# Turning queries and keys by projecting with standing weights, two token blocks at a time

## The chip, the cores and the metric

The kernel runs on one core of a Trainium2 chip. Five engines work beside each other, each through its own list of instructions in order: TensorE (PE: matmuls, and PEld, its weight loads), VectorE (DVE), ScalarE (ACT), GpSimd (POOL) and SyncE (SP, which issues DMAs). They meet through semaphores: an instruction can wait until a counter has reached a value. The metric is device time in microseconds, the median of several runs.

## What is computed

One layer on x of 32 sequences of 32 tokens, 512 wide (1024 tokens): cross attention to a context of 257 rows per sequence, then *retention*, then a feed-forward block, each on the normed x and added to it. The change lies in retention:

```python
Q = split_heads(x @ Wq); K = split_heads(x @ Wk); V = split_heads(x @ Wv)
G = jax.nn.swish(x @ Wg + bg)
scores = jnp.einsum('bhtd,bhsd->bhts', Q, K) / scale
ret = jnp.einsum('bhts,bhsd->bhtd', scores * Dmask[None], V)
ln = (ret - mu) / jnp.sqrt(var + LN_EPS) * ln_gamma + ln_beta
return ln * G @ Wo + bo
```

with 16 heads of 32. The feed-forward block is a BitLinear pair 512 to 2048 to 512 with a Gelu between: activations rounded to 8 bits per token, ternary weights.

## The kernel before, in words

First comes cross attention, sequence by sequence (to about 482 us), then its output product (`project_output`), then the **tail**: the 1024 tokens go through retention and feed-forward in T = 8 tiles of 128 tokens (t = 0 to 7). The tail is written out by hand, one list per engine, in functions of the same names on each: `first_tail`, `second_tail`, and `tail(t)`, lines 741 to 804 on PE, 1068 to 1106 on ACT, 1633 to 1686 on DVE; PE, ACT and DVE loop over t = 3 to 6. `tail(t)` works on three tiles at once: retention of tile t, gating and output of tile t-1, the hidden row of tile t-2 (down product) and of t-1 (up product).

A product of fp32 values (`product`, line 241) splits both sides into a high and a low fp32r part and runs three matmuls for each of 4 chunks of 512, so 12 matmuls. For a tile the normed tokens `tn` are turned (`turn_tokens`, L607), copied as `tT` high by ACT and low by DVE. Then `project_tokens(t, n)` (L610) forms Q, K, V and G: `tT` stands as weights, the weight matrix moves with 512 columns, and tokens come out as rows. Q and K must stand head dimension first for the scores, so ACT copies them (`keep_projected`, L1028) and PE turns them back, 8 fp32 transposes (`turn_queries_keys`, L633), and ACT copies those again (`keep_queries_keys`, L1034).

Then `retention_scores` (L645), `decay_scores` on DVE (L1573), `retain` (L658), ACT's `keep_retained` (L1066), `turn_retained` (L667), and on DVE `scale_retained` (its first step is r_stats, L1463) and `gate_retained` (L1610). The next `tail` goes on with `turn_gated` (L673), ACT `gated_high` and DVE `gated_low` (L1623, gT_low), `project_gated` (product with Wo), DVE `add_retained` (L1630), `measure_normed` and `quantise_tokens` (to `yq`, L1550), an SP transpose DMA `yqT<-yq` (`turn_quantised`, L372), `feed_up` (up product in quarters of 512, L698), `bias_hidden` (L1557), ACT's Gelu (L1039), `measure_part` (L1580), `scale_hidden`, ACT's `round_hidden` (L1044), `limit_hidden` (to `hq`, L1594), SP transposes `hqT<-hq` (L361), `feed_down` (L737), `add_forward` (L1617) and the store.

PSUM has 8 banks. V uses bank 3 (`QKVG_BANK`), which is also the third quarter's of the up product (`UP_BANK`) and the third of the scores (`S_BANK`):

```python
QKVG_BANK = (0, 1, 3, 2)
S_BANK = (5, 6, 3, 1)
UP_BANK = (5, 6, 3, 4)
if n == 2 and ffn:
    pe.wait_ge(h_biased, 4 * (t - 2) + 3)
```

so V of tile t waits until DVE has read the third hidden quarter of tile t-2.

Of the kernel before, what the change touches and what calls it, by code (L numbers as in the profile page):

```python
# [22 lines left out]
ALU = mybir.AluOpType  # L23
# [29 lines left out]
def build_block(nc, x, ctx_t, last_t, mask, ident, decay,  # L53
                w_xq, w_xk, w_xv, w_xo, w_q, w_k, w_v, w_g, w_o, w_1, w_2,
                b_xq, b_xk, b_xv, b_xo, b_g, b_o, gamma, beta, b_1, b_2, last_values, out):
    with ExitStack() as stack:
# [216 lines left out]
        QKVG_BANK = (0, 1, 3, 2)  # L273
# [112 lines left out]
        def _(pe):  # L386
# [215 lines left out]
            def turn_tokens(t):  # L602
                pe.wait_ge(t_scaled, t + 1)
                if tokens_bank(t) == 2 and later(t):
                    pe.wait_ge(gates_biased, t)
                for c in range(C):
                    last = pe.transpose(bank[tokens_bank(t)][:, c * P:(c + 1) * P], tn[:, c * P:(c + 1) * P], idf[:, :])  # L607
                last.then_inc(t_turned, 1)

            def project_tokens(t, n, ffn=True):  # L610

                if isinstance(t, int) and t == 0:
                    pe.wait_ge(*((weights_low, 2), (weights_low, 3), (placed_low, 1), (placed_low, 2))[n])
                    if n < 2:
                        pe.wait_ge(o_added, T - 1 + n)
                if n == 0:
                    pe.wait_ge(tT_low, t + 1)
                    if ffn:
                        pe.wait_ge(yT_kept, 1)
                if n == 1 and later(t):  # L620
                    pe.wait_ge(s_decayed, 4 * t)
                if n == 2 and ffn:
                    pe.wait_ge(h_biased, 4 * (t - 2) + 3)
                if n == 3 and later(t):
                    pe.wait_ge(gT_low, t)
                product(pe, bank[QKVG_BANK[n]][:, :], lambda i, c: tT[i][:, c, :],
                        lambda j, c: wt["qkvg"[n]][j][:, c, :]).then_inc(t_projected, 1)
# [1164 lines left out]
```

## Time and profile before

| what | value |
|---|---|
| median of 3 runs | 719.85 us (718.88 to 720.29) |
| the profiled execution: its time, its span | 719.65 us, 717.9 us |
| PE busy | 701.8 us, 98% |
| DVE, ACT, POOL busy | 52%, 46%, 17% |
| the chain that ended last | PE 93%, DVE 5% |

The span is from the first to the last instruction on the core. Busy time of PE counts matmuls that overlap once; a matmul's own duration (0.39 us for 512 columns) is longer than the distance to the next, as they are pipelined.

### The profile page before, as it was taken

To read this page: it belongs to the slowest core of one execution; us is meant where nothing else is said; L and a number is where in the kernel's file an instruction comes from. 1 tells how busy PE (TensorE), PEld (TensorE's weight loads), DVE (VectorE), ACT (ScalarE), POOL (GpSimd) and SP (SyncE) were. 2 spreads that over 40 slices of the span, in tenths; PEclk is the share of its full clock that TensorE was granted. 3 is DMA by queue.
4 is the path that set the end of the run, shared out by engine and by line. 5 is a ranking of instruction groups with operands and counts; after the bars stand their busy time and mean duration, and the time that the engine had idled before them with its cause. 6 is when DMAs were issued, how large, how long until landed. Compare 5 with 4: busy or idle time off the path is not lost.

```text
span 717.9 us, 16782 instructions
## 1 busy us (share of the span) xinstructions
PE 701.8 (98%) x6633; PEld 542.5 (76%) x6648; DVE 370.7 (52%) x1094; ACT 328.1 (46%) x647; POOL 122.3 (17%) x192
## 2 busy tenths in 40 slices
PE   9999999999999999999999999999999999999986
PEld 8787877877877877877877877877766766766743
DVE  6637225225225225225225223268379797888785
ACT  4425555555344444444444434554324433442443
POOL 0115010010210110110110000002242234324120
PEclk9999999999999999999999999999999999999999
DMA  9313352252131231231221131416001102102101
GB/s 317 98 38 125 122 181 94 95 180 92 35 122 33 94 122 33 93 122 33 94 64 33 35 122 63 154 42 233 2 1 37 42 12 52 44 7 51 45 1 44
DMA packets 49439, 57.51 MB, mean 80 GB/s; under 512 B 17888, under 2 KB 38624, under 8 KB 48128
## 3 DMA queue, kind: packets, MB, share of 16 engines
q1 hardware_dynamic: 44992, 39.27, 18.0%
q0 software_dynamic: 3328, 16.78, 6.3%
q10 hardware_dynamic: 1088, 1.05, 0.4%
q8 instruction: 19, 0.31, 0.2%
q14 instruction: 12, 0.10, 0.1%
HBM read 51.12 MB, written 2.16 MB: 74 GB/s over the span
## 4 chain that ended last, share of the span: by engine, by line
PE 93%; DVE 5%; issue 2%; ACT 1%; POOL 0%; DVEq 0%
PE bank L244 67%; PE bank L520 4%; PE bank L698 3%; PE bank L534 3%; PE bank L511 3%; PE bank L737 2%; PE bank L398 2%; PE bank L411 2%; PE bank L658 1%; PE bank L645 1%; PE bank L633 1%; DVE s_sb L1573 1%; DVE h_max L1580 1%; PE bank L457 1%; DVE h_sb L1557 1%
## 5 line engine op out<-in xcount | busy, mean ns | idle before, releaser
L1410 DVE TENSOR_TENSOR o_sb<-last_part,bank 128x128 f32<-128x128 f32 x32 | 9.2, 288 | 195.0 <-PE bank L534 195.0
L244 PE MATMUL bank<-ctx_high,wk_high 128*128 128x512 f32 x240 | 96.5, 402 | 0.0
L244 PE MATMUL bank<-wv_high,ctx_high 128*128 128x512 f32 x240 | 96.3, 401 | 0.0
L244 PE MATMUL bank<-ctx_high,wk_low 128*128 128x512 f32 x240 | 93.7, 390 | 0.0
L244 PE MATMUL bank<-wv_high,ctx_low 128*128 128x512 f32 x240 | 93.6, 390 | 0.0
L244 PE MATMUL bank<-wv_low,ctx_high 128*128 128x512 f32 x240 | 93.6, 390 | 0.0
L244 PE MATMUL bank<-ctx_low,wk_high 128*128 128x512 f32 x240 | 93.5, 389 | 0.0
L911 ACT ACTIVATE probs<-probs,nmax 128x257 f32<-128x257 f32 x128 | 63.7, 500 | 42.5 <-DVE nmax L1390 42.5
L917 ACT ACTIVATE vals<-bank 128x512 f32<-128x512 f32 x60 | 35.9, 598 | 89.3 <-PE bank L244 89.3
L906 ACT ACTIVATE kT<-bank,bxk 128x512 f32<-128x512 f32 x60 | 41.5, 691 | 70.1 <-PE bank L244 70.1
L244 PEld LDWEIGHTS bank<-ctx_high,wk_high 128*128 128x128 f32 x240 | 45.1, 188 | 14.8 <-issue 6.5
L244 PEld LDWEIGHTS bank<-wv_high,ctx_high 128*128 128x128 f32 x240 | 45.1, 188 | 14.6 <-issue 6.2
L244 PEld LDWEIGHTS bank<-ctx_high,wk_low 128*128 128x128 f32 x240 | 45.0, 188 | 9.7
L244 PEld LDWEIGHTS bank<-wv_high,ctx_low 128*128 128x128 f32 x240 | 45.1, 188 | 9.5
L244 PEld LDWEIGHTS bank<-wv_low,ctx_high 128*128 128x128 f32 x240 | 45.2, 188 | 8.5
L244 PEld LDWEIGHTS bank<-ctx_low,wk_high 128*128 128x128 f32 x240 | 45.1, 188 | 8.4
L1390 DVE CUSTOM_DVE_ANT_0 probs<-bank,mbias 128x257 f32<-128x257 f32 x128 | 47.6, 423 | 5.6 <-issue 5.6
L1187 POOL DMA_DIRECT2D stage<-in_w x16 | 11.2, 698 | 153.8 <-ACT stage L951 97.4
L1334 DVE TENSOR_TENSOR ctx_low<-raw,ctx_high 128x1024 fp32r<-128x1024 f32 x30 | 36.8, 1226 | 1.0
L1175 POOL COPY kT<-lastK 128x4 f32<-128x4 f32 (+1 forms) x32 | 6.3, 197 | 179.9 <-PE bank L511 162.0
L922 ACT ACTIVATE pT<-bank 128x512 f32<-128x512 f32 x64 | 34.7, 596 | 2.9 <-PE bank L520 2.9
L520 PE MATMUL bank<-idf,probs 128*128 128x128 f32 x256 | 33.1, 272 | 0.0
(237 smaller groups left out, 1369.4 us busy)
## 6 DMA issues: line engine op xcount, KB each, us to landing
stage<-in_w POOLq DMA_DIRECT2D x16, 1024.0 KB, 6.0
raw<-in_ctx_t SPq DMA_DIRECT2D x30, 512.0 KB, 4.0
X<-in_x SPq DMA_DIRECT2D x4, 512.0 KB, 9.3
v_last<-last_values SPq DMA_DIRECT2D x32, 64.0 KB
out<-X SPq DMA_DIRECT2D x8, 256.0 KB, 2.3
stage<-in_w_xk SPq DMA_DIRECT2D x4, 256.0 KB, 4.6
first_raw<-in_ctx_t ACTq DMA_DIRECT2D x4, 256.0 KB, 5.8
stage<-in_w_xv SPq DMA_DIRECT2D x1, 1024.0 KB, 9.3
```

The source lines that it names most:

```text
L244: last = pe.matmul(to, left(i, c), right(j, c), start=(c == 0 and i + j == 0), stop=(c == C - 1 and i == 1))
L398: last = pe.matmul(bank[m][:, :], wk[i][:, c, m * P:(m + 1) * P], ctxs[0][j][:, c, :, :].rearrange("p b k -> p (b k)"), start=(c == 0 and ...
L511: last = pe.matmul(bank[4 + g][S * place:S * (place + 1), 0:KEYS], qs[par][rows, g, :], kT[rows, g, par, :], start=True, stop=True)
L520: last = pe.transpose(bank[4 + half][:, g * P:(g + 1) * P], probs[:, g, half * P:(half + 1) * P], idf[:, :])
L534: last = pe.matmul(bank[3][DH * j:DH * (j + 1), g * DH:(g + 1) * DH], pT[:, half, g, j * S:(j + 1) * S], vals[:, par, half, h * DH:(h + 1) ...
L698: last = pe.matmul(bank[UP_BANK[n]][:, :], yqT[:, c, :], w1q[:, c, n * 512:(n + 1) * 512], start=(c == 0), stop=(c == C - 1))
L906: act.activation(kT[:, m, :, 0:KEYS_MOST], bank[m % 3][:, :].rearrange("p (b k) -> p b k", b=2), ACT.Identity, bias=bxk[:, m:m + 1]).then_ ...
L911: act.activation(probs[:, g, :], probs[:, g, :], ACT.Exp, bias=nmax[:, g:g + 1], scale=-1.0, accum_out=rowsum[:, g:g + 1]).then_inc(exps_r ...
L917: act.activation(vals[:, which, half, :], bank[VALUES_BANK[n]][:, :], ACT.Copy).then_inc(values_kept, 1)
L922: act.activation(pT[:, half, :, :], bank[4 + half][:, :].rearrange("p (g n) -> p g n", g=C), ACT.Copy).then_inc(probs_kept, 1)
L1334: dve.tensor_tensor(low, raw[:, :, :], high.bitcast(F32), ALU.subtract).then_inc(context_split, 1)
L1390: dve.tensor_tensor_reduce(out=probs[:, g, :], in0=bank[4 + g][:, 0:KEYS], in1=mbias[:, :], scale=-SCALE, scalar=BIG, op0=ALU.add, op1=ALU ...
```

## The change

Q and K are computed for two tiles at a time (k = 0 to 3) and come out head dimension first: chunks of the weight matrix stand, and the turned tokens of both tiles move, 256 columns a matmul. `project_queries_keys(k, n, half)` does half of Q (n = 0) or K (n = 1), 24 matmuls into one bank; the 8 transposes per tile and two of the copies go. `tT`, `tqT` and `tkT` hold two tiles; tokens are normed two tiles ahead; `tail` is split into `even_tail`, `odd_tail` and `last_tail`, with new orders and no loops; V is followed at once by the scores in an even tail, and stands first in an odd one. Tiles in on-chip memory are placed anew: `gT` and `hq` over `s_sb`, `rT_sb` over `y_sb`, `r_sb` over one of two `tn`. `decay_scores` waits for the transposes of `hq`. The core of the diff (indentation shortened):

```diff
-tn, rT_sb = sb("tn", [D], F32, R + 40 * K), sb("rT_sb", [C, P], F32, R + 40 * K)
-tT = pair("tT", [C, P], R + 42 * K)
-q_sb, k_sb = sb("q_sb", [D], F32, R + 46 * K), sb("k_sb", [D], F32, U + 8 * K)
-tqT, tkT = sb("tqT", [C, P], F32, U + 10 * K), sb("tkT", [C, P], F32, U + 12 * K)
-gT = pair("gT", [C, P], U + 10 * K)
+tT = pair("tT", [C, 2, P], R + 40 * K)
+tqT, tkT = sb("tqT", [C, 2, P], F32, R + 56 * K), sb("tkT", [C, 2, P], F32, U + 8 * K)
+y_sb, rT_sb = sb("y_sb", [D], F32, U + 12 * K), sb("rT_sb", [C, P], F32, U + 12 * K)
 v_sb = sb("v_sb", [D], F32, U + 14 * K)
 z_sb, th_sb = sb("z_sb", [D], F32, U + 64 * K), sb("th_sb", [D], F32, U + 66 * K)
-s_sb = sb("s_sb", [HG, C, P], F32, U + 68 * K)
-r_sb, y_sb = sb("r_sb", [D], F32, U + 76 * K), sb("y_sb", [D], F32, U + 78 * K)
-tqT_second, tkT_second = sb("tqT_second", [C, P], F32, R + 48 * K), sb("tkT_second", [C, P], F32, R + 50 * K)
-h_sb, hq = sb("h_sb", [FF], F32, R + 48 * K), sb("hq", [FF], BF16, R + 56 * K)
-hqT = sb("hqT", [FC, P], BF16, R + 60 * K)
+s_sb, gT = sb("s_sb", [HG, C, P], F32, U + 68 * K), pair("gT", [C, P], U + 68 * K)
+hq = sb("hq", [FF], BF16, U + 72 * K)
+r_sb, tn = sb("r_sb", [D], F32, U + 76 * K), [sb(f"tn{i}", [D], F32, U + 76 * K + 2 * K * i) for i in range(2)]
+h_sb, hqT = sb("h_sb", [FF], F32, R + 48 * K), sb("hqT", [FC, P], BF16, R + 60 * K)
...
+TOKENS_BANK = (2, 3, 1, 0, 0, 2, 0, 2)
+def tokens_row(t):
+    return tn[0 if t == 0 else 1 - t % 2]
...
-QKVG_BANK = (0, 1, 3, 2)
+V_BANK, G_BANK = 3, 2
+def queries_keys_bank(k, n, half):
+    return {(1, 0, 1): 7, (1, 1, 0): 2}.get((k, n, half), half)
 S_BANK = (5, 6, 3, 1)
 UP_BANK = (5, 6, 3, 4)
...
     def turn_tokens(t):
         pe.wait_ge(t_scaled, t + 1)
...
+        if TOKENS_BANK[t] == 2 and t:
+            pe.wait_ge(gates_biased, t - 1)
+        for c in range(C):
+            last = pe.transpose(bank[TOKENS_BANK[t]][:, c * P:(c + 1) * P], tokens_row(t)[:, c * P:(c + 1) * P], idf[:, :])
+        last.then_inc(t_turned, 1)
+    def project_queries_keys(k, n, half):
+        if half == 0:
+            pe.wait_ge(*((weights_low, 3) if n else (tT_low, 2 * k + 2)))
+        if k == 0 and n == 0:
+            pe.wait_ge(o_added, T - 1 + half)
+            pe.wait_ge(weights_low, 2)
+        if n == 1:
+            pe.wait_ge(qk_kept, 4 * k + 1 + half)
+        weight = wt["qk"[n]]
+        for m in (2 * half, 2 * half + 1):
+            last = product(pe, bank[queries_keys_bank(k, n, half)][:, m % 2 * 2 * P:(m % 2 + 1) * 2 * P], lambda i, c: weight[i][:, c, m * P:(m + 1) * P],
+                           lambda j, c: tT[j][:, c, :, :].rearrange("p b n -> p (b n)"))
+        last.then_inc(qk_projected, 1)
+    def project_tokens(t, to, w, signal):
+        product(pe, bank[to][:, :], lambda i, c: tT[i][:, c, t % 2, :],
+                lambda j, c: w[j][:, c, :]).then_inc(signal, 1)
+    def project_v(t):
+        if t == 0:
+            pe.wait_ge(placed_low, 1)
+        if t >= 2:
+            pe.wait_ge(h_biased, 4 * (t - 2) + 3)
+        project_tokens(t, V_BANK, wt["v"], v_projected)
+    def project_g(t):
+        if t == 0:
+            pe.wait_ge(placed_low, 2)
+        else:
             pe.wait_ge(gates_biased, t)
...
+        project_tokens(t, G_BANK, wt["g"], g_projected)
     def retention_scores(t):
...
+        pe.wait_ge(qk_kept, 4 * (t // 2) + 4)
+        pe.wait_ge(v_kept, t + 1)
         for g in range(C):
             for j in range(HG):
                 rows = slice(DH * j, DH * (j + 1))
...
+                last = pe.matmul(bank[S_BANK[j]][:, g * P:(g + 1) * P], tkT[rows, g, t % 2, :], tqT[rows, g, t % 2, :],
                                  start=True, stop=True)
                 if g == C - 1:
                     last.then_inc(s_ready, 1)
...
     def first_tail():
...
+        for n in range(2):
+            for half in range(2):
+                project_queries_keys(0, n, half)
+        project_v(0)
         retention_scores(0)
...
+        project_g(0)
         retain(0)
...
+    def second_tail():
+        project_v(1)
         turn_retained(0)
...
+        project_g(1)
+        turn_gated(0, 0)
+        turn_tokens(2)
+        project_gated(0, 4, False)
+        turn_tokens(3)
+        pe.wait_ge(tT_low, 3)
         retention_scores(1)
...
+        project_queries_keys(1, 0, 0)
+        project_queries_keys(1, 0, 1)
+        pe.wait_ge(qk_kept, 5)
+        turn_quantised(0)
+        pe.wait_ge(gates_biased, 2)
+        project_queries_keys(1, 1, 0)
         retain(1)
...
+        feed_up(0, (0,))
+        pe.wait_ge(qk_kept, 6)
         turn_retained(1)
...
+        feed_up(0, range(1, 4))
+    def even_tail(t):
+        pe.wait_ge(qk_kept, 2 * t + 3)
+        turn_gated(t - 1, 2)
+        project_queries_keys(t // 2, 1, 1)
         project_gated(t - 1, 4)
...
+        project_v(t)
         retention_scores(t)
...
+        project_g(t)
+        feed_down(t - 2)
+        pe.wait_ge(s_decayed, 4 * t + 1)
+        feed_up(t - 1, (0,))
         retain(t)
...
+        feed_up(t - 1, (1,))
+        turn_retained(t, t - 1)
+        feed_up(t - 1, (2, 3))
+    def odd_tail(t):
+        project_v(t)
+        turn_gated(t - 1, 0)
+        project_g(t)
+        project_gated(t - 1, 4)
+        retention_scores(t)
+        feed_down(t - 2)
+        turn_tokens(t + 1)
+        pe.wait_ge(s_decayed, 4 * t + 1)
+        feed_up(t - 1, (0,))
+        retain(t)
+        turn_tokens(t + 2)
+        feed_up(t - 1, (1,))
+        turn_retained(t, t - 1)
+        feed_up(t - 1, (2,))
+        project_queries_keys((t + 1) // 2, 0, 0)
+        feed_up(t - 1, (3,))
+        project_queries_keys((t + 1) // 2, 0, 1)
+        project_queries_keys((t + 1) // 2, 1, 0)
+    def last_tail(t):
+        project_v(t)
+        turn_gated(t - 1, 0)
+        project_g(t)
+        project_gated(t - 1, 4)
+        retention_scores(t)
+        feed_down(t - 2, range(FC // 2))
+        turn_quantised(t - 1)
+        retain(t)
+        feed_up(t - 1, (0,))
+        turn_retained(t, 0, 1)
+        feed_up(t - 1, (1, 2, 3))
     turn_tokens(0)
     project_output(T - 2)
     pe.wait_ge(OT_kept, B)
+    turn_tokens(1)
     project_output(T - 1)
     first_tail()
     second_tail()
...
+    for t in (2, 4):
+        even_tail(t)
+        odd_tail(t + 1)
+    even_tail(T - 2)
+    last_tail(T - 1)
...
+    def keep_queries_keys(k, n, half):
+        if k == 0 and n == 0 and half == 0:
+            act.wait_ge(weights_low, 3)
+        act.wait_ge(qk_projected, 4 * k + 2 * n + half + 1)
+        act.activation((tqT, tkT)[n][:, 2 * half:2 * half + 2, :, :].rearrange("p m b n -> p (m b n)"),
+                       bank[queries_keys_bank(k, n, half)][:, :],
+                       ACT.Copy).then_inc(qk_kept, 1)
+    def keep_v(t):
+        act.wait_ge(v_projected, t + 1)
+        act.activation(v_sb[:, :], bank[V_BANK][:, :], ACT.Copy).then_inc(v_kept, 1)
...
+    def even_tail(t):
         for n in range(4):
             activate_hidden(t - 2, n)
...
+        gated_high(t - 1, 2)
+        keep_queries_keys(t // 2, 1, 1)
         round_hidden(t - 2, 0)
         round_hidden(t - 2, 1)
...
+        keep_v(t)
+        gate_tanh(t)
+        keep_retained(t)
+    def odd_tail(t, more=True):
+        for n in range(4):
+            activate_hidden(t - 2, n)
+        keep_v(t)
+        gated_high(t - 1, 0)
+        round_hidden(t - 2, 0)
+        round_hidden(t - 2, 1)
         gate_tanh(t)
         if more:
             tokens_high(t + 1)
...
+        else:
             keep_quantised(t - 1)
         keep_retained(t)
+        if more:
+            tokens_high(t + 2)
+            keep_queries_keys((t + 1) // 2, 0, 0)
+            keep_queries_keys((t + 1) // 2, 0, 1)
+            keep_queries_keys((t + 1) // 2, 1, 0)
...
     def scale_tokens(t):
         dve.wait_ge(t_rstd, t + 1)
-        dve.tensor_scalar(tn[:, :], tile(t), t_norm[1][:, 0, 0:1], t_norm[3][:, 0:1],
+        if t:
+            dve.wait_ge(t_turned, max(t - 1, 1))
+        dve.tensor_scalar(tokens_row(t)[:, :], tile(t), t_norm[1][:, 0, 0:1], t_norm[3][:, 0:1],
...
     def decay_scores(t):
         for j in range(HG):
             dve.wait_ge(s_ready, 4 * t + j + 1)
+            if t >= 2 and j >= 2:
+                dve.wait_ge(hT_landed[j - 2], 16 * (t - 1))
             dve.tensor_tensor(s_sb[:, j, :, :], bank[S_BANK[j]][:, :].rearrange("p (c n) -> p c n", c=C),
                               dec[:, j, :, :], ALU.mult).then_inc(s_decayed, 1)
...
     def first_tail():
...
+        measure_tokens(2)
+        scale_tokens(2)
+        decay_scores(0)
         gate(0)
...
         finish_gate(0)
     def second_tail():
+        measure_tokens(3)
         scale_retained(0)
         gate_retained(0)
...
+        gated_low(0, 0)
+        tokens_low(2)
+        scale_tokens(3)
+        gate(1)
+        tokens_low(3)
         add_retained(0, 4)
         measure_normed(0)
...
         quantise_tokens(0)
+        decay_scores(1)
         finish_gate(1)
...
+    def tail(t):
+        odd, more = t % 2, t < T - 1
         scale_retained(t - 1)
         bias_hidden(t - 2, 0)
         gate_retained(t - 1)
...
         measure_part(t - 2, 0, 2)
         measure_part(t - 2, 1, 2)
         scale_hidden(t - 2, 2, 2 * (t - 2) + 2, h_quant)
...
+        gated_low(t - 1, 0 if odd else 2)
+        if t + 2 < T:
+            measure_tokens(t + 2)
         limit_hidden(t - 2, 0)
         limit_hidden(t - 2, 1)
+        if t + 2 < T:
+            scale_tokens(t + 2)
         add_retained(t - 1, 4)
         measure_normed(t - 1)
...
         quantise_tokens(t - 1)
...
+        if odd:
+            gate(t)
         decay_scores(t)
+        if not odd:
+            gate(t)
         if more:
             add_forward(t - 2)
         finish_gate(t)
...
+        if odd and more:
             tokens_low(t + 1)
+            tokens_low(t + 2)
```

## Rows read from the trace of the kernel before

**Rows 1.** Busy time by stretch: us, then each engine's busy time (and instructions), PEclk.
```profile
493.64:530.00 36.36, 35.00 (x276) 28.41 (x276) 22.49 (x38) 11.38 (x18) 9.55 (x14) 1.00 0.08 30
...
566.79:591.96 25.17, 24.85 (x175) 18.10 (x177) 21.18 (x43) 9.76 (x16) 8.60 (x10) 1.00 0.17 37
```

**Rows 2.** The chain of waits through one tile: start, us, engine, line.
```profile
591.96 5.50 PE bank L244 x24
597.46 0.87 PE bank L633 x8
...
601.09 1.10 PE bank L645 x32
602.36 3.40 PE bank L737 x15
...
607.06 1.01 PE bank L658 x32
...
609.50 1.73 PE bank L698 x8
611.23 5.47 PE bank L244 x24
```

**Rows 3.** Timeline of DVE: r_stats of tiles 2, 4, 6 and 7.
```profile
559.17 0.70 DVE L1463 BATCH_NORM_STATS2 r_stats<-bank 128x6 f32<-128x512 f32 x1 [0.93 <-PE bank L667]
...
609.54 0.70 DVE L1463 BATCH_NORM_STATS2 r_stats<-bank 128x6 f32<-128x512 f32 x1 [0.80 <-PE bank L667]
...
659.89 0.70 DVE L1463 BATCH_NORM_STATS2 r_stats<-bank 128x6 f32<-128x512 f32 x1 [0.80 <-PE bank L667]
...
683.90 0.69 DVE L1463 BATCH_NORM_STATS2 r_stats<-bank 128x6 f32<-128x512 f32 x1
```

**Rows 4.** Timeline of DVE: steps of one tile, and add_retained of the last tail.
```profile
597.60 0.69 DVE L1630 TENSOR_TENSOR X<-X,bank 128x512 f32 x1 [1.96 <-PE bank L244]
...
602.04 1.37 DVE L1550 TENSOR_SCALAR yq<-y_sb 128x512 bf16<-128x512 f32 x1
...
612.59 2.06 DVE L1557 SCALAR_TENSOR_TENSOR h_sb<-bank,y_quant,row_b 128x512 f32<-128x512 f32 x3
614.57 2.33 DVE L1580 TENSOR_REDUCE h_max<-h_sb 128x1 f32<-128x1024 f32 x2
...
673.01 0.69 DVE L1630 TENSOR_TENSOR X<-X,bank 128x512 f32<-128x512 f32 x1 [1.86 <-PE bank L244]
```

**Rows 5.** Timeline of ACT: a copy out of PSUM, and three Gelus.
```profile
591.56 0.60 ACT L1028 ACTIVATE k_sb<-bank 128x512 f32<-128x512 f32 x1 [0.92 <-PE bank L244]
...
613.37 1.95 ACT L1039 ACTIVATE h_sb<-h_sb 128x512 f32<-128x512 f32 x3 [0.69 <-DVE h_sb L1557]
```

**Rows 6.** DMA: one issue on SP's queue; all transposes, median us to landing.
```profile
603.49 1.20 SPq L372 DMA_TRANSPOSE yqT<-yq  x1
```
```profile
hqT<-hq SPq DMA_TRANSPOSE x12, 3.2
yqT<-yq SPq DMA_TRANSPOSE x5, 2.4
```

**Rows 7.** PE: bf16 transposes; fp32 matmuls of 32 columns, and their weight loads (ns).
```profile
697.75 0.62 PE L707 MATMUL bank<-idb,hq 128*128 128x128 bf16 x8 [0.46 <-DVE hq L1594]
```
```profile
42.98 3.66 PE L451 MATMUL bank<-lastT,stage 128*128 128x32 f32 x32
```
```profile
L451 PEld LDWEIGHTS bank<-lastT,stage x32: 190/192/192, 42.9 to 46.3; 128*128 128x128 f32 x32
```

**Rows 8.** Busy time and PEclk of short stretches; PE's wait ahead of the last products.
```profile
542.00:544.00 2.00, 0.79 (x4) 0.32 (x2) 1.86 (x7) 0.78 (x1) 0.00 (x0) 1.00 0.00 0
...
709.00:710.00 1.00, 1.00 (x7) 0.52 (x6) 0.00 (x0) 0.23 (x1) 0.00 (x0) 0.52 0.00 0
...
712.00:713.00 1.00, 1.00 (x5) 0.36 (x4) 0.00 (x0) 0.00 (x0) 0.00 (x0) 0.77 0.54 207
```
```profile
707.23 1.25 PE L719 MATMUL bank<-idb,hq 128*128 128x128 bf16 x12 [1.51 <-DVE hq L1720]
```

More of the change, by code:

```diff
@@ L603, in turn_tokens @@
                 pe.wait_ge(t_scaled, t + 1)
-                if tokens_bank(t) == 2 and later(t):
-                    pe.wait_ge(gates_biased, t)
[L606 to L627, printed above, removed]
@@ L644, in retention_scores @@
                         rows = slice(DH * j, DH * (j + 1))
-                        last = pe.matmul(bank[S_BANK[j]][:, g * P:(g + 1) * P], keys[rows, g, :], queries[rows, g, :],
+                        last = pe.matmul(bank[S_BANK[j]][:, g * P:(g + 1) * P], tkT[rows, g, t % 2, :], tqT[rows, g, t % 2, :],
                                          start=True, stop=True)
@@ L668, in turn_retained, with turn_gated @@
                 last.then_inc(r_turned, 1)
-            def turn_gated(t):
+            def turn_gated(t, to):
                 pe.wait_ge(r_gated, t + 1)
                 for c in range(C):
-                    last = pe.transpose(bank[2][:, c * P:(c + 1) * P], r_sb[:, c * P:(c + 1) * P], idf[:, :])
+                    last = pe.transpose(bank[to][:, c * P:(c + 1) * P], r_sb[:, c * P:(c + 1) * P], idf[:, :])
                 last.then_inc(g_turned, 1)
@@ L763, in second_tail @@
                 retain(1)
-                project_tokens(2, 0, False)
+                feed_up(0, (0,))
+                pe.wait_ge(qk_kept, 6)
                 turn_retained(1)
-                project_tokens(2, 1, False)
-                pe.wait_ge(qkv_kept, 7)
-                turn_quantised(0)
-                feed_up(0, range(4))
-            def tail(t, more=True):
-                if later(t - 2):
-                    project_tokens(t, 0)
-                    project_tokens(t, 1)
-                turn_gated(t - 1)
-                project_tokens(t, 2)
+                feed_up(0, range(1, 4))
@@ L807, in _ @@
             second_tail()
-            tail(2)
-            with pe.Fori(3, T - 1) as t:
-                tail(t)
-            tail(T - 1, more=False)
-            turn_gated(T - 1)
+            for t in (2, 4):
[3 more added lines that the diff above has]
+            last_tail(T - 1)
+            turn_gated(T - 1, 2)
             feed_down(T - 3, range(FC // 2, FC - 2))
@@ L1110, in _ @@
             second_tail()
-            tail(2)
-            with act.Fori(3, T - 1) as t:
-                tail(t)
-            tail(T - 1, more=False)
+            for t in (2, 4):
+                even_tail(t)
+                odd_tail(t + 1)
+            even_tail(T - 2)
+            odd_tail(T - 1, more=False)
             def round_quarter(n):
@@ L1128, in _ @@
             activate_hidden(T - 2, 1)
-            gated_high(T - 1)
+            gated_high(T - 1, 2)
             activate_hidden(T - 2, 2)
@@ L1686, in _ @@
             second_tail()
-            tail(2)
-            with dve.Fori(3, T - 1) as t:
+            for t in range(2, T):
                 tail(t)
-            tail(T - 1, more=False)
             dve.wait_ge(h_ready, 2 * (T - 2))
@@ L1699, in _ @@
             bias_hidden(T - 2, 3)
-            gated_low(T - 1)
+            gated_low(T - 1, 2)
             for n in range(4):
```

154 lines of the change are left out of this document (40 added, 114 removed).

## Prediction, made before the changed kernel had run

> **What bounds the kernel now.** I read the stretches first. In the tail, where the change is, one tile of 128 tokens takes 25.17 us; TensorE (PE) is busy for 24.85 of that and VectorE (DVE) for 21.2, while the tile stages ahead of it, 493.64 to 530, already run at 35.0 of 36.36 [rows 1]. Next the chain of waits: through a whole tile it stays on PE [rows 2]. The reader is to see there the price of each PE step: a product of 12 matmuls of 512 columns is half of 5.47, 2.73 us, so 0.228 each; the turning of queries and keys (8 transposes, L633) 0.87, four transposes 0.44; scores with their gap 1.2; a quarter of the up product 0.87 to 0.91; all 16 down matmuls 3.6; retain 1.1. Last the DVE's own timeline. Its first step for a tile, r_stats, needs turn_retained of the tile before, and DVE runs strictly in program order, so I count in **laps** from one r_stats to the next. Tile 2's stands at 559.17, tile 4's at 609.54, tile 6's at 659.89, tile 7's at 683.90 [rows 3]: 50.35 for two laps, 24.0 for the last. So PE bounds a lap, with DVE about 4 us behind.
>
> **What goes.** Per tile the 8 fp32 transposes, 0.87 us [rows 2], 7.0 in all. ScalarE (ACT) loses 4 of its 8 copies of 0.60 per two tiles [rows 5]; it is not the bound, so I take nothing. DVE, POOL and SP keep their instruction counts: token measuring and scaling move one tile earlier, POOL's t_rstd with them, and no DMA is added. Bank 3, yqT and hq stay single. The loops are written out; the chain shows no gap where they turn [rows 2], so nothing for that.
>
> **The new matmuls.** Two products of 12 become, for two tiles, 4 groups of 24 with 256 columns. The columns are the same, but the weight loads double. Cost by columns: 0.228 / 512 x 256 = 0.114 us. The bf16 transposes of 128 columns don't speak against it: 8 in 0.62 with the pipeline's end, at most 0.078 each. A floor is the fp32 row with only 32 moving columns: 32 in 3.66 us, 0.109 to 0.114 each, which is the load of 128 weight columns [rows 7]. So loads just hide. Lower end 0.109; upper end 0.228, as for 512 columns. I take 0.114, as it is by columns and just above the floor: 2.73 per group, no change. (The Trainium skill, TensorE: Matmul & The Clock Gate, section Back-to-back issue gap, has 262 cycles for 256 columns, an estimate of 0.109 us. The 0.228 measured for 512 is above its 518 cycles too, so the row decides; by the page the sum would be 1.8 us lower.)
>
> **What moves.** Before, each tile had its own Q and K products, 5.47 us, between the tile's end and its V product. After, all 10.9 us for a pair stand between turn_retained of the odd tile (after which the even one follows) and turn_gated. So an odd tile's lap, say tile 2's r_stats to tile 3's, has no Q or K, and an even lap has all four groups.
>
> *Odd lap.* PE work: two up quarters 1.8, V 2.73, turn 0.44, G 2.73, gated product 2.73, scores 1.2, down 3.6, turn 0.44, up quarter 0.9, retain with its gaps 1.3, turn 0.44, up quarter 0.9, turn 0.44: 19.7 us. DVE needs about 22: 25.17 less its waits of 1.96, 0.80 and some 0.3 [rows 3, 4]. Two waits come out in the open.
> (1) project_v stands first and waits for h_biased 4(t-2)+3, as V and the third up quarter share bank 3. That is the third bias. DVE does r_stats, r_sb, a bias, the gate, then two more biases: in the trace r_stats is at 609.54, and the row of three biases begins at 612.59 and lasts 2.06 [rows 3, 4], so its second ends near 614.05, 4.5 after r_stats. PE's up quarters end 1.65 after r_stats (611.23 [rows 2]). Q and K covered this until now; after, PE stands 2.9 us, and turn_gated, G and the gated product queue behind it.
> (2) add_retained waits for the gated product: 4.55 + 8.6 (V, turn, G, gated product) + 0.2 to drain = 13.4 after r_stats (it waits 1.96 before, too [rows 4]). From there to yq's end is 5.4 (597.60 to 603.41 less the scaling of tokens, 0.4, which moves ahead), 18.8, and the yqT transpose lands 2.4 after issue [rows 6]: 21.3. PE arrives at the up product 4.55 + 13.9 = 18.5 after r_stats (the down product and turn_tokens are in the 13.9). PE stands 2.9 again.
> Lap: 19.7 + 2.9 + 2.9 = 25.5, against 25.17: **+0.3**. The hqT transposes (3.2 to landing [rows 6]) land just as the down product wants them; an overrun goes into wait (2). The added hT_landed wait in decay_scores comes 4 us after that landing: nothing.
>
> *Even lap.* PE work: two up quarters 1.8, three QK groups 8.2, turn 0.44, the last QK group 2.73, gated product, V and G 8.2, scores 1.2, down 3.6, up quarters 1.8, retain 1.3, turn 0.44: 29.7. Three waits:
> (a) turn_gated waits for qk_kept of the third group: matmul drain 0.2 and a copy 0.6 [rows 5], 0.9.
> (b) ACT copies that third group *before* the four Gelus of the hidden row, since its queue is in order. The Gelus take 4 x 0.65 [rows 5], gated_high comes after them, and DVE's second maximum needs the fourth Gelu (1.2 [rows 4]), then 0.65 for the scales, 0.65 for gated_low: some 5.1 us after turn_gated starts, while PE has 0.44 + 2.73 to do. PE stands 1.9.
> (c) scores follows V directly and needs v_sb: 0.9. Before, the gated product lay between.
> Lap: 29.7 + 3.7 = 33.3, against 25.17: **+8.1**. DVE has idle time here that it cannot use, since the next r_stats is not there.
>
> *Head, to tile 2's r_stats.* PE has done tile 3's Q and K by then (+5.5), three 0.87 less (-2.6), one token turn went into the output stage (-0.4): +2.4. Waits: before, the 65.3 us from the first Q to 559.17 less 60.5 of such steps, 4.8. After, I count 6.9: scores(0) for v_sb 0.9, gT_low(0) 1.5, tT_low(3) 0.4, r_gated(1) 0.6, gT_low(1) 2.5 (DVE's maxima first), scores(2) 0.9, small gaps. With 0.2 for the later start: **+4.8**.
>
> *Last lap.* Wait (1) again; add_retained is 13.4 after r_stats in place of 13.1 (673.01 [rows 3, 4]): **+0.3**. After that the work is as before.
>
> Sum: 4.8 + 0.3 + 8.1 + 0.3 + 8.1 + 0.3 = 21.9 (odd laps to tiles 3 and 5, even laps to 4 and 6, the last to 7). The profiled execution took 719.65 (span 717.9, 1.75 around it), 0.2 under the median, which I let stand: **741.5 us**.
>
> **Rivals.**
> *PE stays the bound* (faster). The saved transposes come out one to one: 719.65 - 7.0 = 712.7. For it: PE is saturated in every lap [rows 1, 2]. Its place is bank 3 at the odd tile's V, and it decides there: DVE's third bias must be done when the up quarters end, 2.9 us sooner than its rows allow, and even laps must lend their spare DVE time to odd ones. Against it: the r_stats wait. 0.07.
> *Only the imbalance costs.* If every short wait above hides, an odd lap is DVE's 22.1 plus the second tokens_low 0.7, 22.8 (-2.4), an even one PE's 29.7 (+4.5), the head +2.4: 2.4 - 2.4 + 4.5 - 2.4 + 4.5 = +6.6, 726.3. It is the floor of the slower case. 0.09.
> *The clock falls.* After 1.51 us without a matmul and a few short transposes, the granted clock falls from 1.00 to 0.5 (2.4 to 1.2 GHz) at 709 and is back in the course of 712 [rows 8]; some 3.5 us at half speed cost 1.75. Five or six waits of 2.9 us (odd laps and the last) could each do this: up to +10, 751.5. Against it: a stretch earlier in the tail with PE busy for only 0.79 of 2 us is at full [rows 8]. (The Trainium skill, same page, Part 1, says that the throttled state is the default and activity releases it; the 709 row agrees.) 0.16.
> *Loads don't hide.* If a matmul of 256 columns costs its load's shown 0.19 us, 16 groups x 24 x 0.074 = 28 us more, 770. Against it: the 0.109 row, whose loads show 0.19 too [rows 7]. 0.03.
> *Nothing to see* (within 0.2%, 1.4 us, about what a measurement here can tell): head and laps cancel. 0.02.
>
> **How the numbers follow.** My forecast without a fall of the clock has 0.63. Faster 0.07, same 0.02, slower 0.91. The range reaches from the imbalance case (726) to the clock case (752), and leaves out the faster side, the unhidden loads and part of those two edges.
>
> **What would show it.** Right: r_stats of odd tiles 25 to 26 us after the one before, of even ones 33; PE idle near 2.9 ahead of L244 wv in odd tiles, ended by DVE h_sb; near 3 ahead of the first up quarter, ended by the yqT DMA or the decays; 24 matmuls of 256 columns in 2.7 us; granted clock 1.00. Wrong: laps near 24.3 with PE saturated (first rival); 256-column matmuls off 0.114; idle before V absent, so bank 3 is read sooner than I say; even laps without waits; a clock under 1.00 in odd laps.

## The result and the profile after

The changed kernel takes 750.48 us (median of 6 runs, 748.93 to 750.73) against 719.09 of the kernel before (6 runs, 716.69 to 720.29): ratio 1.0432, 95% interval 1.0413 to 1.0451. The profiled execution took 750.49, its span is 748.5 and its mean granted clock 0.984. So the profile's difference is 30.6 us of span (748.5 less 717.9), and the forecast had 21.9 for it.

The stretches of the changed kernel, cut where r_stats begins (tile 1's at 538.90, tile 2's at 566.70, and so on), answer to [rows 1] and [rows 3]. Columns as there; the third number from the end is PEclk.

```profile
538.90:566.70 27.80, 24.13 (x167) 16.63 (x168) 20.91 (x43) 8.30 (x12) 7.32 (x10) 0.94 0.12 24
566.70:597.09 30.39, 23.51 (x147) 15.49 (x148) 22.14 (x45) 8.18 (x12) 9.29 (x11) 0.83 0.15 32
597.09:630.40 33.31, 30.30 (x235) 23.93 (x236) 21.15 (x43) 9.04 (x14) 7.38 (x10) 1.00 0.13 29
630.40:655.97 25.57, 19.48 (x147) 13.20 (x148) 22.14 (x45) 8.14 (x12) 8.54 (x11) 1.00 0.16 37
655.97:689.25 33.28, 30.28 (x235) 23.93 (x236) 19.89 (x39) 9.04 (x14) 6.69 (x9) 1.00 0.13 28
689.25:716.65 27.40, 19.73 (x133) 13.57 (x134) 18.57 (x39) 7.70 (x11) 6.17 (x8) 0.88 0.13 30
716.65:748.50 31.85, 24.35 (x133) 12.17 (x133) 24.42 (x55) 13.29 (x19) 2.77 (x5) 1.00 0.07 25
```

The reader is to see two things. The laps that keep the clock at 1.00 came out as worked out: 33.31 and 33.28 for even ones (forecast 33.3) and 25.57 for an odd one (25.5). The three others, to tile 2 (27.80), to tile 3 (30.39) and to tile 7 (27.40), do not have the clock at 1.00, and what lies beyond the forecast lies in them and ahead of them. The last row is what follows the last lap. Against the kernel before: head +7.5 (forecast 4.8), the lap to tile 3 +5.2 (0.3), even laps +8.1 each (8.1), the lap to tile 5 +0.4 (0.3), the last lap +3.4 (0.3), and what follows it -2.15 (0). That is the 30.6.

Next PE's timeline of the same execution: the first and the forty-ninth of a run of 256-column matmuls, then the long waits. In brackets: idle time before the row, and who ended it.

```profile
493.89 0.28 PE L241 MATMUL bank<-tT_high,wq_high 128*128 128x256 f32 x1
...
499.64 0.28 PE L241 MATMUL bank<-tT_high,wk__high 128*128 128x256 f32 x1
...
547.62 0.50 PE L241 MATMUL bank<-wo_high,gT_high 128*128 128x512 f32 x1 [2.05 <-DVE gT_low L1680]
...
571.10 0.50 PE L241 MATMUL bank<-wv_high,tT_high 128*128 128x512 f32 x1 [2.71 <-DVE h_sb L1612]
...
590.52 1.87 PE L703 MATMUL bank<-w1q,yqT 128*128 128x512 bf16 x4 [3.79 <-DVE s_sb L1630]
...
634.80 0.50 PE L241 MATMUL bank<-wv_high,tT_high 128*128 128x512 f32 x1 [2.71 <-DVE h_sb L1612]
...
652.01 1.02 PE L703 MATMUL bank<-w1q,yqT 128*128 128x512 bf16 x4 [3.17 <-DMA yqT<-yq]
...
693.65 0.50 PE L241 MATMUL bank<-wv_high,tT_high 128*128 128x512 f32 x1 [2.71 <-DVE h_sb L1612]
...
712.29 1.93 PE L663 MATMUL bank<-s_sb,v_sb 128*32 128x128 f32 x32 [2.93 <-DVE s_sb L1630]
```

So 48 matmuls of 256 columns take 5.75 us (493.89 to 499.64), 0.120 each and 2.87 for a group of 24, not 0.114 and 2.73. Waits (1) and (2) of the odd lap stand where they were put, with the releasers named: 2.71 ahead of V, ended by the third bias, and 3.17 ahead of the first up quarter, ended by the yqT transpose (in tile 3 3.79, ended by the decays).

The chain of waits through the even lap (start, us, engine, line) shows the other three:

```profile
601.66 5.76 PE bank L241 x48
...
607.45 0.60 ACT tkT L1063
608.04 1.05 ACT h_sb L1074 x2
...
609.12 2.36 DVE h_max L1637 x2
...
612.18 0.70 DVE gT_low L1680
...
612.93 5.76 PE bank L241 x24
...
618.72 0.61 ACT v_sb L1069
...
619.46 1.17 PE bank L650 x32
```

The chain leaves PE for ACT's copy of the third group (tkT), goes through Gelus that stand behind that copy, DVE's maxima and gT_low, and comes back to PE for the gated product; it leaves again for v_sb ahead of the scores. PE stands 0.69, 1.31 and 0.78 there (forecast 0.9, 1.9, 0.9).

Last the granted clock in short stretches, columns as in [rows 8]:

```profile
550.00:552.00 2.00, 2.00 (x7) 1.57 (x6) 0.49 (x1) 0.00 (x0) 0.00 (x0) 0.57 0.85 165
572.00:574.00 2.00, 2.00 (x7) 1.57 (x6) 1.97 (x3) 0.37 (x1) 0.00 (x0) 0.55 0.04 8
590.00:592.00 2.00, 1.48 (x4) 0.43 (x4) 1.97 (x4) 0.00 (x0) 0.01 (x1) 0.50 0.00 0
592.00:594.00 2.00, 2.00 (x33) 1.38 (x32) 0.51 (x1) 0.00 (x0) 1.92 (x2) 0.50 0.00 0
636.00:638.00 2.00, 2.00 (x12) 1.62 (x12) 1.93 (x4) 0.21 (x2) 0.00 (x0) 1.00 0.00 0
652.00:654.00 2.00, 1.99 (x37) 1.14 (x37) 1.97 (x5) 0.00 (x0) 0.00 (x0) 1.00 0.00 0
696.00:698.00 2.00, 2.00 (x7) 1.46 (x6) 1.09 (x5) 0.01 (x1) 0.00 (x0) 0.50 0.00 0
713.00:714.00 1.00, 1.00 (x24) 0.77 (x16) 0.00 (x0) 0.00 (x0) 1.00 (x1) 0.50 0.00 0
```

Behind the wait of 2.05 ahead of tile 2's gated product, the two long waits of tile 3 and the two of tile 7 PE runs at half clock (0.5, that is 1.2 of 2.4 GHz). Behind the two of tile 5, which at 2.71 and 3.17 are no shorter, it does not. V takes 4.38 in tile 3 (571.10 to 575.48, where the next PE step begins) and 2.86 in tile 5 (634.80 to 637.66). The fall does not come with the end of the wait: in tile 3 the matmuls of V still start 0.23 to 0.24 apart from 571.43 to 572.13, and only then 0.36 to 0.43.

The end of the kernel has one more such place. Ahead of the last products PE waits as long as in the kernel before [rows 8], 1.51 us, but the clock stays at full:

```profile
739.97 1.25 PE L724 MATMUL bank<-idb,hq 128*128 128x128 bf16 x12 [1.51 <-DVE hq L1780]
```
```profile
740.00:745.00 5.00, 4.86 (x32) 2.36 (x32) 2.46 (x6) 1.97 (x4) 0.00 (x0) 1.00 0.07 25
```

The -2.15 is for the most part this.

### The profile page after: what moved, and what is told of

The parts are those of the page before. It is cut to its first block, busy times and chain, and to the rows that moved or that the text cites. A ratio compares the mean times of both kernels' runs of the same rounds, so it can differ in the third digit from the quotient of the medians.

```text
span 748.5 us, 16818 instructions
## 1 busy us (share of the span) xinstructions
PE 707.2 (94%) x6761; PEld 550.6 (74%) x6776; DVE 373.9 (50%) x1094; ACT 319.6 (43%) x631; POOL 121.0 (16%) x192
## 4 chain that ended last, share of the span: by engine, by line
PE 88%; DVE 8%; issue 2%; ACT 1%; DMA 0%; DVEq 0%; SPq 0%
PE bank L241 66%; PE bank L520 4%; PE bank L534 3%; PE bank L511 3%; PE bank L703 3%; PE bank L398 1%; PE bank L411 1%; DVE h_sb L1612 1%; PE bank L742 1%; PE bank L663 1%; DVE h_max L1637 1%; PE bank L650 1%; PE bank L457 1%; DVE s_sb L1630 1%; DVE r_sb L1659 1%
## 5 line engine op out<-in xcount | busy, mean ns | idle before, releaser
L703 PE MATMUL bank<-w1q,yqT 128*128 128x512 bf16 x121 | 31.7, 397 | 7.9 <-DVE s_sb L1630 3.8
```

What stands on the lines that cost most here:

```text
L703: last = pe.matmul(bank[UP_BANK[n]][:, :], yqT[:, c, :], w1q[:, c, n * 512:(n + 1) * 512], start=(c == 0), stop=(c == C - 1))
```

## Experiments

The theory: an in-order PE queue makes laps of two lengths, with the waits that the prediction named; the miss beyond it is the clock. Rivals: the width of the matmuls is the loss; the bank of V is the loss; the imbalance alone is. Where a kernel has no range beside its time, it is a single run; the six of the changed kernel lie within 1.8 us.

**1. The clock alone.** Matmuls whose result nobody reads stand in the long waits of the changed kernel, in even, odd and last tails (the lots of the odd ones are shown); a wait for `r_added` puts one lot late into its wait. All else is as it was.

```diff
+            def run_on(to, count):
+                for _ in range(count):
+                    pe.matmul(bank[to][:, :], w1q[:, 0, 0:P], w1q[:, 0, 0:512], start=True, stop=True)
...
+                run_on(0, 11)
                 project_v(t)
...
+                pe.wait_ge(r_added, t)
+                run_on(4, 12)
                 pe.wait_ge(s_decayed, 4 * t + 1)
...
```

> The changed kernel with matmuls whose result nobody reads in the long waits of the tail (ahead of the gated product in even tails; ahead of V, of the first up quarter and of retain in odd ones), each lot shorter than its wait. It tells the clock's share from the waits' share. If idle PE lets the clock fall and that is the 9 us between 741.5 and 750.5: granted clock 1.00 through the tail, lap to tile 3 25.5 as the lap to tile 5, even laps still 33.3, total 741 to 743. If the falls are not from idle time, or the waits themselves are longer than thought: total within 2 us of 750.

741.3 us, clock 0.997. Its stretches from tile 2's r_stats to tile 3's and from 4's to 5's, and two rows of DVE's timeline, one near the end of each:

```profile
564.90:591.19 26.29, 24.45 (x170) 15.43 (x171) 22.13 (x44) 8.14 (x12) 9.24 (x11) 1.00 0.19 36
...
624.47:650.06 25.59, 24.45 (x170) 15.42 (x171) 22.13 (x45) 8.14 (x12) 8.55 (x11) 1.00 0.16 37
```
```profile
590.52 0.69 DVE L1540 TENSOR_TENSOR tT_low<-bank,tT_high 128x512 fp32r<-128x512 f32 x1 [1.40 <-ACT tT_high L1050]
...
649.38 0.69 DVE L1540 TENSOR_TENSOR tT_low<-bank,tT_high 128x512 fp32r<-128x512 f32 x1 [0.69 <-ACT tT_high L1050]
```

Head -1.8, the lap to tile 3 -4.1 (30.39 to 26.29), the last lap -3.1; the others within 0.03. The times differ by 9.2 (750.49 to 741.3). Of the head's 1.8, 0.2 lies ahead of tile 0's r_stats, where nothing was edited, so the clock's fall costs some 8.8. The 0.7 by which the first of the two laps shown is still longer goes with a wait of DVE behind ACT's tT_high, 1.40 in place of 0.69, which I did not have.

**2. The width alone.** The kernel before, with its Q and K products as 24 matmuls of 256 columns in place of 12 of 512; nothing else.

```diff
-                product(pe, bank[QKVG_BANK[n]][:, :], lambda i, c: tT[i][:, c, :],
-                        lambda j, c: wt["qkvg"[n]][j][:, c, :]).then_inc(t_projected, 1)
+                for half in range(2 if n < 2 else 1):
+                    part = slice(256 * half, 256 * half + 256) if n < 2 else slice(0, D)
+                    last = product(pe, bank[QKVG_BANK[n]][:, part], lambda i, c: tT[i][:, c, :],
+                                   lambda j, c: wt["qkvg"[n]][j][:, c, part])
+                last.then_inc(t_projected, 1)
```

> The kernel before with its Q and K products cut into halves of 256 moving columns, 24 matmuls in place of 12; nothing else changes. It measures the narrower matmul alone. If 24 take 2.87 us, as in the changed kernel (48 in 5.75): 0.28 us more per tile in laps that PE fills, 1.7 to 2.3 us in all, about 721. If the doubled weight loads are what made the changed kernel slow (0.19 each): 3.4 us more per tile, 740 or more. By columns alone (0.114): no change.

719.6 us (717.63 to 720.4) against 719.32: ratio 1.0009, interval 0.999 to 1.0028. One lap of it, the stretch behind its last r_stats, and the same last stretch of the kernel before:

```profile
559.43:584.84 25.41, 25.09 (x199) 19.38 (x200) 21.20 (x44) 9.76 (x15) 8.50 (x10) 1.00 0.17 38
...
685.29:717.50 32.21, 24.34 (x133) 12.20 (x133) 24.43 (x55) 13.39 (x19) 3.08 (x6) 1.00 0.07 25
```
```profile
683.90:717.90 34.00, 26.04 (x133) 12.79 (x133) 24.43 (x55) 13.39 (x19) 3.10 (x6) 0.95 0.06 24
```

A lap costs 0.2 more (25.41 against 25.2, where 0.28 was expected), 1.4 up to the last r_stats, and in this execution the end gives 1.8 back, since its clock stays at 1.00: there the kernel before fell [rows 8]. Here the width is worth no more than some 1.4 us of a loss of 30.8, and the rival on it falls.

**3. V in a bank of its own.** In the changed kernel, V of tiles 3, 5 and 7 goes to bank 1, so that it need not wait for the third bias.

```diff
-        V_BANK, G_BANK = 3, 2
+        G_BANK = 2
+        def v_bank(t):
+            return 1 if t >= 3 and t % 2 else 3
...
-                if t >= 2:
+                if t >= 2 and t % 2 == 0:
                     pe.wait_ge(h_biased, 4 * (t - 2) + 3)
...
```

> The changed kernel with V of tiles 3, 5 and 7 in bank 1, so that project_v no longer waits for the third bias. If bank 3 is what holds the odd laps: no idle time ahead of V in those tiles, the gated product starts some 1.7 us sooner after r_stats, odd laps (r_stats of tile 2 to 3, 4 to 5) near 23.8 us at full clock against 30.4 and 25.6, even laps unchanged at 33.3, total 738 to 745. If only the clock's falls made lap 3 long, and not this wait: lap 5 stays at 25.6 and the total stays within 2 us of 750.

743.2 us, as expected in total. The wait of 2.71 is gone. PE's waits in tile 5 then, and the stretch from tile 4's r_stats to tile 5's:

```profile
635.17 0.50 PE L241 MATMUL bank<-wo_high,gT_high 128*128 128x512 f32 x1 [1.07 <-DVE gT_low L1684]
...
640.11 3.40 PE L746 MATMUL bank<-w2q,hqT 128*128 128x512 bf16 x15 [0.83 <-DMA hqT<-hq]
...
646.45 1.54 PE L707 MATMUL bank<-w1q,yqT 128*128 128x512 bf16 x4 [2.50 <-DVE s_sb L1634]
```
```profile
626.45:651.97 25.52, 21.07 (x147) 14.02 (x148) 22.11 (x44) 8.20 (x12) 9.02 (x11) 0.93 0.17 37
```

Two waits come up in its place, gT_low 1.07 and hqT 0.83, and the one ahead of the up product is 2.50, ended by the decays, where it was 3.17. The first up quarter now starts 20.00 behind r_stats (626.45 to 646.45), not 21.61 (630.40 to 652.01), so the bank cost PE some 1.6 there. But behind this wait the clock falls, as it had not in tile 5 before (the four up matmuls take 1.54, not 1.02), and the lap stays at 25.5 where 23.8 was expected. What the total gains lies in the laps to tile 3 (30.39 to 26.58) and to tile 7 (27.40 to 24.13), where the granted clock is higher too (0.94 and 0.93, not 0.83 and 0.88). So the length of no lap here prices the bank alone; experiment 5 has laps at full clock.

**4. ACT's order.** In the even lap the copy of the third group stands behind the Gelus, and turn_gated no longer waits for it in tiles 4 and 6.

```diff
-                pe.wait_ge(qk_kept, 2 * t + 3)
+                if t == 2:
+                    pe.wait_ge(qk_kept, 2 * t + 3)
...
+                if t > 2:
+                    keep_queries_keys(t // 2, 1, 0)
...
-                    keep_queries_keys((t + 1) // 2, 1, 0)
```

> The changed kernel with the copy of the third Q/K group of tiles 4/5 and 6/7 moved behind the four Gelus and gated_high in ScalarE's list, and without PE's wait for that copy ahead of turn_gated in those tails (its bank is not the one that turn_gated writes). If ScalarE's order is what holds the even laps: idle ahead of turn_gated (0.69) and ahead of the gated product (1.31) gone in tiles 4 and 6, even laps 33.3 to about 31, total 745 to 746. If PE's own work fills the even laps anyway: laps stay at 33.3.

750.27 us: nothing gained. Stretches from tile 3's r_stats to 4's, from 4's to 5's and from 7's to the end, and the first up quarter of the second:

```profile
597.23:628.04 30.81, 29.80 (x235) 23.86 (x236) 21.04 (x42) 9.04 (x14) 6.70 (x10) 1.00 0.14 31
628.04:656.47 28.43, 22.33 (x147) 14.77 (x148) 22.12 (x45) 8.13 (x12) 9.27 (x11) 0.88 0.15 33
...
714.87:748.40 33.53, 26.44 (x133) 12.94 (x134) 24.43 (x54) 13.28 (x19) 2.77 (x5) 0.94 0.06 24
```
```profile
651.22 1.87 PE L703 MATMUL bank<-w1q,yqT 128*128 128x512 bf16 x4 [3.18 <-DMA yqT<-yq]
```

The even lap fell by 2.5 as it should (33.31 to 30.81; the second one as much), so waits (a) and (b) are real. But the odd lap behind it rose from 25.57 to 28.43: its waits are the same 2.71 and 3.18, and this time the clock fell behind them (the four up matmuls take 1.87, not 1.02). And the end rose from 31.85 to 33.53: behind the same wait of 1.51 the clock fell here, in the changed kernel's execution it had not. Two laps shorter by 2.5 each, a lap longer by 2.9 and an end longer by 1.7 leave nothing; for that reason the expectation of the total (745 to 746) missed.

**5. All short waits gone.** The edits of experiments 3 and 4 together, and G ahead of the scores in even tiles, which covers v_sb:

```diff
                 project_v(t)
+                project_g(t)
                 retention_scores(t)
-                project_g(t)
```

> The changed kernel with three repairs together: V of tiles 3, 5, 7 in bank 1; ScalarE's copy of the third Q/K group behind the Gelus (tiles 4 to 7); in even tails G ahead of the scores, so that v_sb's copy is hidden. If laps are what counts: even laps 30.0 (30.8 measured for the second repair alone, less 0.8), odd laps 24.3 at full clock and up to 26.6 where it falls; total 733 to 739, still above 719. If the waits only shift elsewhere: 743 or more.

736.48 us, with the clock at 0.94, 0.88, 0.93 and 0.93 in the head, the two odd laps and the last one; even laps 29.83. Then the same with unread matmuls in the waits that are left:

> The three repairs, and matmuls whose result nobody reads in the waits that are left (gated product of tile 2, first up quarter of odd tails, the last tail). It shows the laps at full clock. Odd laps 24.3, even laps 30.0, total 731 to 733. That sum, 54.3 for a pair against 50.34 before, would be the imbalance: DVE's chain in one lap, PE's work in the other. If the imbalance were not the reason, a pair should come down to PE's own 50.

728.05 us, clock 1.00 in every lap. The stretches from tile 4's r_stats to 5's and from 5's to 6's, and PE's two waits in the first:

```profile
617.78:641.85 24.07, 22.19 (x160) 14.51 (x161) 22.12 (x44) 8.17 (x12) 8.36 (x11) 1.00 0.18 39
641.85:671.68 29.83, 29.51 (x235) 23.91 (x236) 19.80 (x39) 9.06 (x14) 6.63 (x9) 1.00 0.14 32
```
```profile
626.51 0.50 PE L241 MATMUL bank<-wo_high,gT_high 128*128 128x512 f32 x1 [1.08 <-DVE gT_low L1698]
...
631.41 3.40 PE L746 MATMUL bank<-w2q,hqT 128*128 128x512 bf16 x15 [0.75 <-DMA hqT<-hq]
```

At full clock an odd lap is 25.59 - 24.07 = 1.5 shorter than in experiment 1. That is what the bank of V is worth, not its 2.71, as the other two edits lie in even tails, and experiment 4 left the odd lap's waits as they were. The even lap is now 29.51 of PE's own work in 29.83 us. The pair of laps takes 53.9, against 50.35 before the change [rows 3], with no wait of the even lap left: this is the imbalance. The odd lap is bounded by DVE's chain: DVE is busy for 22.12 of its 24.07 us, and its next r_stats comes right behind the second tT_low, which had waited 0.75 for ACT's tT_high. This is read from the trace; no run here makes that chain shorter.

```profile
641.18 0.69 DVE L1545 TENSOR_TENSOR tT_low<-bank,tT_high 128x512 fp32r<-128x512 f32 x1 [0.75 <-ACT tT_high L1054]
641.85 0.70 DVE L1529 BATCH_NORM_STATS2 r_stats<-bank 128x6 f32<-128x512 f32 x1
```

The time lies 3 below the 731 to 733 expected; 0.9 of that is a tail that starts earlier than in the run before (tile 0's r_stats at 516.74, not 517.67).

**6. Is the even lap PE's own?** The last kernel, with eleven unread matmuls of 512 columns (2.5 us) behind the scores of tiles 4 and 6.

```diff
                 retention_scores(t)
+                if t > 2:
+                    run_on(0, 11)
                 feed_down(t - 2)
```

> The kernel with three waits of TensorE taken away and its remaining waits filled (728.05, even laps 29.83), with eleven more matmuls of 512 columns whose result nobody reads behind the scores of tiles 4 and 6, 11 x 0.2275 = 2.5 us in each of those two even laps and nothing else. If an even lap is now set by TensorE's own work (the imbalance), both even laps come out at 29.83 + 2.5 = 32.3 and the time at 728.05 + 5.0 = 733.1. If a chain of the other engines sets it (decays, token rows, ACT's copies), the padding lies beside it: even laps within 0.5 of 29.83 and 728 to 729.

734.82 us; the stretch from tile 5's r_stats to 6's:

```profile
646.25:678.46 32.21, 32.21 (x248) 24.98 (x247) 19.79 (x39) 9.04 (x14) 6.58 (x9) 1.00 0.13 30
```

Both even laps grow by 2.4 (29.83 to 32.21); the odd lap stays (24.09). So PE sets the even lap, and the other engines do not. The total grew by 6.8, as tile 0's r_stats, ahead of the edit, stands 2.1 later in this execution.

**7. Moving work from the even lap into the odd one.** To the kernel of three edits (736.48): both tokens are turned and split ahead of the decays, and the first Q group of the next pair is done in the odd lap, behind the down product, where PE had waited for yqT. On DVE, G is read behind the decays.

```diff
-                feed_down(t - 2)
                 turn_tokens(t + 1)
+                feed_down(t - 2, range(FC // 2))
+                pe.wait_ge(r_added, t)
+                turn_tokens(t + 2)
+                feed_down(t - 2, range(FC // 2, FC))
+                project_queries_keys((t + 1) // 2, 0, 0)
                 pe.wait_ge(s_decayed, 4 * t + 1)
...
-                turn_tokens(t + 2)
...
-                project_queries_keys((t + 1) // 2, 0, 0)
+                project_queries_keys((t + 1) // 2, 0, 1)
...
```

> The three repairs, and the first Q group of the next pair moved from the even lap into the odd one, into PE's wait for the yqT transpose; for that both token tiles are turned and split before the decays, and G is read after them. If the imbalance is what is left: even laps 27.1, odd laps 25.2, a pair 52.3, total 725 to 729. If odd laps are bound by DVE so closely that its two tokens_low ahead of the decays show in full: odd laps 26.5 or more and the total above 731.

730.62 us: even laps 26.96 and 26.95, odd ones 25.37 and 25.40, the clock 0.94 in the head and 0.88 in the last lap. The laps came out as expected; the total lies 1.6 above, and the end, where the clock fell again (33.58 at 0.93, against 31.85), accounts for about as much. Then with unread matmuls in the waits of the head and the last lap:

> The kernel with the first Q group moved into the odd lap (730.62; granted clock .94 in the lap before tile 3's r_stats, .88 in the last), with unread matmuls of 512 columns in tile 2's wait before the gated product and in the last tile's wait for the quantised rows, and nothing else. If what is left of its loss in those two laps is the clock, the lap of tile 2 falls from 26.85 to 25.2 and the last from 23.87 to 22.7: 730.62 - 1.65 - 1.2 = 727.8, still above the kernel before, since the pair of laps stays at 52.35 against 50.35. If the clock isn't what these two laps lose by, 730 to 731.

725.3 us (724.3 to 725.76) against 718.76: ratio 1.0097, interval 1.0076 to 1.0117. Its stretches from tile 4's r_stats to 5's and from 5's to 6's:

```profile
615.57:640.99 25.42, 22.94 (x173) 15.97 (x172) 22.04 (x44) 8.79 (x13) 8.43 (x11) 1.00 0.17 37
640.99:667.94 26.95, 26.95 (x213) 21.03 (x212) 19.79 (x38) 8.44 (x13) 6.55 (x9) 1.00 0.15 35
```

The even lap falls by the group that it lost (2.9), the odd one grows by 1.3 only. The two edited laps came out as expected (25.18 and 22.70); the total is 2.5 below: against the kernel without these matmuls, tile 0's r_stats stands 1.7 earlier in the profiled execution and the end is 1.7 shorter, places where nothing was edited. This is the best version found with queries and keys turned, and it is still 1% slower: 52.4 for the pair against 50.35.

**8. The clock at the end of the kernel before.** Six more unread matmuls in its wait of 1.51 ahead of the last products [rows 8].

```diff
             feed_down(T - 2, range(FC), 2)
+            pe.wait_ge(h_biased, 4 * (T - 1) + 3)
+            keep_running(6)
             turn_quarter(0)
```

> The kernel before, with six more unread bf16 matmuls of 512 columns (about 1.3 us) in TensorE's wait ahead of the last products, which is 1.51 long in its trace, so that the clock doesn't fall there. If that fall (709 to 712 in the profiled run, end of 34.0 against 31.9 and 32.2 in runs without it) belongs to most runs of the kernel before, which lie in two groups, 715.7 to 716.9 and 719 to 720.4, the median goes to 716.5 to 717.5, ratio about 0.997. If the two groups have another cause, ratio 1.000.

717.43 us (9 runs, 715.69 to 718.01) against 719.39 (14 runs): ratio 0.9968, interval 0.9957 to 0.998. PE's row in place of that of [rows 8]:

```profile
706.36 1.25 PE L719 MATMUL bank<-idb,hq 128*128 128x128 bf16 x12 [0.21 <-DVE hq L1722]
...
708.72 2.75 PE L726 MATMUL bank<-w2q,hqT 128*128 128x512 bf16 x12
```

The last 12 matmuls take 2.75 (before, 3.93 for the same twelve). It is faster than both kernels, by 0.3% against the one before, without the change. It also says that most of the -2.15 of the changed kernel's end is nothing that the change did: the same wait of 1.51 stands there, and in that execution the clock did not fall behind it, while in experiments 4 and 7 (33.53 and 33.58) it did.

## Why the prediction came out as it did

The mechanism of the laps was right: in-order lists, the places of all five waits and their releasers (the decays, which it named beside the yqT DMA, in tile 3). The clock and the price of a matmul were not. The forecast of 741.5, which assumed no fall of the clock, is met by the run with the waits filled (741.3), partly by luck: that run's end is 2.1 shorter than the profiled one of before, and the head and the first odd lap are 0.9 and 0.8 over.

- **The odd lap** (+0.3): right where the clock held (25.57). Waits of 2.71 and 3.17 in place of 2.9 twice.
- **The even lap** (+8.1): right in its sum only. The three waits came to 2.8, not 3.7, and four groups of 24 took 0.55 more than priced.
- **The new matmuls** (0.114): this step failed. They take 0.120, 2.2 us for 16 groups. I took the price by columns because the floor from 32-column rows [rows 7] lay just under it. The measured 0.120 is above both, the 0.109 to 0.114 of a load and the 0.114 by columns; why, no run here shows. (The Trainium skill, TensorE: Matmul & The Clock Gate, section Back-to-back issue gap, gives 262 cycles for 256 columns, an estimate of 0.109 us; the trace has 0.120, and the measurement decides.)
- **The head** (+4.8): +7.5. Some 1.6 of the miss is the clock behind the 2.05 ahead of the gated product, which I had listed as gT_low(1) 2.5 and not as a place where it falls; the rest is about what its 8 groups take beyond their price (8 x 0.14, an estimate).
- **The last lap** (+0.3): +3.4, of which 3.1 is the clock.
- **The clock falls**: given 0.16, and it is what happened, some 9 us by experiment 1 against the up to 10 worked out. That the time lies by this rival's 751.5 is in part luck: tile 5 kept its clock, tile 2 lost it at a place that the rival did not have, and the end was 2.15 shorter. The step that failed is the argument against it, a stretch of 2 us with PE busy for 0.79 at full clock [rows 8]: one stretch that held does not show that six longer waits will. (The Trainium skill, TensorE: Matmul & The Clock Gate, section Loop structure matters more than you think, says that PE goes cold when a long DMA wait stands between matmuls; tiles 3 and 7 agree, tile 5 does not.)
- ***PE stays the bound***: fell. Where experiment 5 fills the waits, PE's real work is 48.7 for two laps (29.51, and 22.19 less thirteen unread matmuls of 0.228), against 49.7 before (24.85 [rows 1] twice); in the changed kernel itself its busy time is 49.8 (30.30 and 19.48), as a matmul ahead of a wait counts with its whole length. But each lap is bounded by itself.
- ***Only the imbalance costs***: the kernel in which the even laps' waits are gone and the clock holds takes 728.05, near its 726.3, but by an end that is 2 shorter than that of the kernel before. The pair is 53.9 where this rival had 52.5, as an odd lap does not go down to DVE's 22.8 but to 24.07.

So the 30.8 us split as 9.2 for the clock (750.49 to 741.3), 13.2 for waits in V's bank, ACT's order and v_sb (741.3 to 728.05), and 8.4 for the imbalance, the head and the wider matmuls, less an end shorter by 2 (728.05 to 719.65). In the first and second part 0.2 and 0.7 are an earlier start of the tail. Why tile 5 kept its clock in the changed kernel and lost it in experiment 4 stays open, as does why it fell behind the 1.51 at the end in some executions and not in others.

## What to carry to other kernels

Work that is done once for two tiles made one long lap and one short here, and the short one gave little back (1.1 at best, 25.17 to 24.07), since another engine's chain, DVE's, bounded it: count each lap by itself, never their mean. When cover moves away from a wait, price the clock behind that wait as well, and test it with matmuls that nobody reads. Taking one wait away prices it only at an unchanged clock and after the next waits have come up: V's 2.71 were worth 1.5.

## What was not expected of the hardware

The same wait of 2.71 us left PE at half clock in tiles 3 and 7 and at full clock in tile 5; a wait of 3.17 left it at full in one kernel, and one of 3.18 at the same place in another at half. A wait of 1.51 us at the end was followed by half clock in the kernel before [rows 8] and in experiment 4, and by full clock in the changed kernel. So in these runs the length of a wait does not by itself tell whether the clock falls. An edit that shortened two laps by 2.5 us each thus gained nothing at all. And 24 matmuls of 256 columns with a load each cost 2.87 us where the weights stand; in experiment 2, where the tokens stand, a lap's 48 cost 0.2 more than 24 of 512 columns.
